# Rotated identities for the shifted window, late waits written first, fewer first idle products and a new order in several phases of a four-layer transformer kernel

## The chip, the cores and the metric

The kernel runs on the 8 cores of one Trainium2 chip. Every core runs the same program on its own input, one batch element of 128 tokens by 128 channels, and on the same weights. No core waits for another. The time is that of the slowest core in microseconds (us), and the figure for a kernel is the median of its runs.

A core has engines that run side by side, each with its own list of instructions: TensorE (PE: matrix products and transposes, the loading of its weights is listed as PEld), VectorE (DVE), ScalarE (ACT), GpSimd (POOL) and SyncE (SP), which here only issues transfers. An engine works its list in order, and waits where the list says so for a semaphore that another engine or a transfer counts up.

## The reference

Four layers follow each other. Layers 0 to 2 are transformer blocks whose normalised input is scaled and shifted by values computed from a condition vector; layer 3 attends to 64 prototypes and mixes three experts. In short:

```python
mod = silu(t_emb) @ ada_w + ada_b                  # shifts, scales, gates of a layer
h = ln(x) * (1 + scale) + shift                    # ahead of each attention and each MLP
# layer 0: self attention of 128 tokens; cross attention to 77 context tokens, masked; GELU MLP
# layer 1: self attention in windows, over tokens that are rolled:
qkv = roll(h @ w_qkv + b_qkv, -32, axis=1).reshape(B, 2, 64, 3, H, D)
attn = softmax(q @ k.T / sqrt(D)); o = roll(attn @ v, 32, axis=1)
x = x + (o @ w_so + b_so) * gate
# cross attention that keeps, for each query, the 16 highest of 77 scores:
top_s, top_i = top_k(scores, 16); attn = softmax(top_s)
x = x + (silu(a) * b @ w_m2 + b_m2) * gate   # gated MLP
# layer 2: self attention with rotary positions and a block mask; cross attention; tanh-GELU MLP
# layer 3: prototypes, router, three experts, gated output
```

Each attention has 16 heads of 8 channels.

## The kernel before

The stages of the four layers are numbered as phases: 0 self attention, 1 cross attention, 2 GELU MLP (layer 0); 3 window attention, 4 top-16 attention, 5 gated MLP (layer 1); 6 rotary self attention, 7 cross attention, 8 tanh-GELU MLP (layer 2); 9 prototypes and 10 experts (layer 3). A core holds its whole tile of 128 x 128 in one piece, so there is no loop over tiles; what is looped over are the phases, and in an attention the 16 heads in 4 chunks of 4 (`c` = 0 to 3). All of it is a chain: each phase needs the result of the one before.

A phase goes like this, with the lines of the profile. DVE takes the mean and variance of X (L1454, L1457, L1459), POOL raises the variance to the power of -1/2 (`rstd`, L541), DVE writes the normalised XN (L1465). TensorE transposes it by a product with the identity (L982), DVE applies scale and shift and writes HT (L1483). TensorE projects it to queries, keys and values (L993 to L1013), the copies of these set `q_ready` and `km_ready`; KM holds the keys laid out by head, so that one product gives the scores of several heads (L1055, in the window L1052). DVE takes the maximum of each row (L1602 to L1608), ACT the exponentials (L722, L726). TensorE transposes them (`transposes`, L1116; the last chunk in two halves by `transposes_last`, L1135), DVE or ACT copies them to PT, and TensorE multiplies by the values (`values`, L1160, in the window L1152). Meanwhile POOL and DVE add up the exponentials (`add_halves`, HALVED, TOTALS); DVE takes the reciprocal `rsum`, spreads it over the channels, and TensorE turns it (`turn_rsum`, L1168). ACT copies the value products to OT (L755), DVE multiplies OT by the turned row (ONT, L1704), and TensorE applies the output projection (`project_out`, L1195) onto a bank that already holds X and the bias (`carry_x` L1176, `add_bias` L1183). In an MLP two layers of products take the place of the attention (L1204, L1212).

Scale and shift of a layer come from the "columns": products of the condition with one block of 128 weights each (L870), which DVE reads into PRM (`read_cols`) in two operations, the sum with the bias (L1496) and one more for the scale (L1504). For phase 0 their weights are a transfer of their own, `w0_ada`.

In phase 3 the tokens are rolled by 32. HT is written in two pieces, of 96 and of 32 columns, so that it stands in rolled order; ONT is written in two pieces that roll back. In phase 4 DVE searches the 16 highest of each row in four steps per chunk half (`top_a`, `left_a`, `top_b`, `left_b`), while TensorE waits for steps of it (`searched`) and runs products of layer 3 that are due later (`hidden_cond_products`).

What sets the order: nothing is planned by a program. The list of each engine is the order in which the function for that engine calls its steps, phase by phase, with special lists for single phases. On TensorE there stand also "idle" products (`idle`, L852), 128 x 512 products of zeros into a bank that is free, whose number at each place is a table, IDLE; they compute nothing and keep TensorE busy. Where an instruction waits for two semaphores, the wait written first in the code is the one that the instruction itself carries in the built program, and the other becomes a semaphore instruction ahead of it.

## Time and profile before

| | us |
|---|---|
| median of 3 timed runs | 112.31 (112.31 to 112.41) |
| the profiled execution, its own time | 111.75 |
| its span on the slowest core (core 0) | 110.0 |
| spans of the other seven cores | 109.1 to 109.9 |
| TensorE busy, products / weight loads | 93.8 / 63.6 |
| DVE busy | 72.6 |
| ACT busy | 60.2 |
| POOL busy | 37.7 |

The profile is of one execution, recorded on the slowest core; times in it count from the start of the span. The spans are given for every core, and so is the mean clock granted to TensorE; the chain of waits is followed back from the last instruction and says what released each step. In the timeline a row gives start, duration, engine, line, operation, sizes and count, and in brackets how long the engine was idle before, and what it waited for. TensorE's share of busy time is the highest, and part of it are the idle products: 55 of them with 18.3 us.

### The profile page before, as it was taken

How to read it: one execution, taken by the hardware profiler on the slowest of the kernel's cores; microseconds unless marked ns; L12 is line 12 of the kernel's file. 1: busy time of each engine (PE TensorE's matmuls, PEld its weight loads, DVE VectorE, ACT ScalarE, POOL GpSimd, SP SyncE). 2: the span in 40 equal slices, each digit the busy share in tenths (PEclk: the TensorE clock that was granted, in tenths of full speed). 3: DMA queues.
4: the chain of work that ended last, by engine and by line, in shares of the span. 5: the costliest groups of instructions: out<-in, count | busy, mean ns of one | idle time of the engine just before them, and what ended most of it. 6: DMA issues, size and time to landing. Idle time of an engine off the chain costs nothing.

```text
span 110.0 us, 2166 instructions; the slowest of 8 cores (109.1 to 110.0 us)
## 1 busy us (share of the span) xinstructions
PE 93.8 (85%) x747; PEld 63.6 (58%) x747; DVE 72.6 (66%) x289; ACT 60.2 (55%) x188; POOL 37.7 (34%) x67
## 2 busy tenths in 40 slices
PE   6999788879899888999765899799689988996980
PEld 2365366357674546747533598364457656795970
DVE  6626984659353586489999658466974885553372
ACT  5604971177565795134467365655951393655760
POOL 8700796025201039503697040210994050201000
PEclk9999999999999999999999999999999999999999
DMA  4895999998300000000000000000000000000000
GB/s 88 161 261 158 305 333 329 369 310 296 140 0 6 0 0 0 0 6 0 0 3 3 0 0 0 6 0 0 0 0 6 0 3 0 0 0 0 6 0 27
DMA packets 2174, 7.74 MB, mean 70 GB/s; under 512 B 753, under 2 KB 1521, under 8 KB 1777
## 3 DMA queue, kind: packets, MB, share of 16 engines
q1 hardware_dynamic: 2016, 7.52, 22.2%
q8 instruction: 6, 0.10, 0.3%
q10 hardware_dynamic: 146, 0.07, 0.2%
q14 instruction: 6, 0.05, 0.1%
HBM read 7.53 MB, written 0.07 MB: 69 GB/s over the span
## 4 chain that ended last, share of the span: by engine, by line
PE 47%; ACT 18%; issue 13%; DVE 10%; POOL 9%; POOLq 1%; DVEq 0%; ACTq 0%
ACT E L722 9%; PE PS L852 8%; PE PS L1160 5%; ACT EC L722 5%; PE PS L1055 3%; POOL rstd L541 3%; PE PS L1135 3%; POOL taken L588 3%; PE PS L1195 3%; POOL EC L592 2%; PE PS L1212 2%; PE PS L1220 2%; PE PS L982 2%; PE PS L1204 2%; ACT HE L777 2%
## 5 line engine op out<-in xcount | busy, mean ns | idle before, releaser
L852 PE MATMUL PS<-zero_b 128*128 128x512 bf16 x55 | 18.3, 429 | 0.9 <-POOL zero_b L530 0.9
L541 POOL TENSOR_TENSOR rstd<-mean_var,minus_half 128x1 f32<-128x1 f32 x10 | 5.6, 563 | 26.1 <-DVE mean_var L1459 26.1
L722 ACT ACTIVATE E<-PS,MX 128x128 f32<-128x128 f32 (+1 forms) x44 | 11.4, 378 | 4.2 <-DVE MX L1602 3.1
L599 POOL TENSOR_TENSOR HS<-E 128x256 f32<-128x256 f32 (+1 forms) x9 | 5.7, 637 | 15.0 <-ACT E L722 15.0
L666 ACT ACT_TABLE_LOAD x8 | 10.3, 1283 | 0.1
L852 PEld LDWEIGHTS PS<-zero_b 128*128 128x128 bf16 x55 | 6.4, 125 | 6.0 <-issue 4.4
L1608 DVE TENSOR_REDUCE MX<-PS 128x4 f32<-128x308 f32 (+2 forms) x18 | 8.7, 531 | 1.7 <-PE PS L1055 0.7
L722 ACT ACTIVATE EC<-PS,MX 128x77 f32<-128x77 f32 x28 | 6.4, 367 | 4.8 <-DVE MX L1608 4.8
L671 ACT ACTIVATE X<-PS 128x128 f32<-128x128 f32 x9 | 2.5, 278 | 11.2 <-DVE stats L1457 11.2
L1465 DVE TENSOR_SCALAR XN<-X,mean_var,rstd 128x128 f32<-128x128 f32 x10 | 3.8, 384 | 7.1 <-POOL rstd L541 7.1
L1657 DVE COPY PT<-PS 128x512 f32<-128x512 f32 (+2 forms) x9 | 5.8, 653 | 1.8 <-PE PS L1116 1.7
L1457 DVE BATCH_NORM_STATS2 stats<-PS 128x6 f32<-128x128 f32 x9 | 2.7, 299 | 6.5 <-PE PS L1195 3.6
L599 POOL TENSOR_TENSOR HS<-EC 128x156 f32<-128x156 f32 x7 | 3.6, 514 | 9.7 <-ACT EC L722 9.7
L1116 PE MATMUL PS<-FIRST,EC 128*77 128x128 f32 x36 | 5.4, 279 | 1.6 <-POOL EC L592 1.2
L1116 PE MATMUL PS<-FIRST,E 128*128 128x128 f32 x30 | 5.1, 285 | 1.8 <-ACT E L722 1.8
L677 ACT ACTIVATE QT<-PS,FIRST 128x128 f32<-128x128 f32 x4 | 1.5, 368 | 9.1 <-PE PS L993 5.5
L1116 PEld LDWEIGHTS PS<-FIRST,EC 128*77 128x77 f32 x36 | 4.1, 147 | 3.2 <-DVE left_b L1634 1.7
L588 POOL TENSOR_SCALAR taken<-left_b 128x308 f32<-128x308 f32 (+1 forms) x4 | 3.5, 885 | 6.4 <-DVE left_b L1634 6.4
L1160 PE MATMUL PS<-PT,VC 77*32 77x128 f32 x96 | 4.3, 280 | 1.6 <-ACT PT L746 1.6
L739 ACT ACTIVATE E<-PS,MX 128x77 f32<-128x77 f32 x16 | 4.3, 322 | 2.1 <-DVE left_a L1622 2.1
L1116 PEld LDWEIGHTS PS<-FIRST,E 128*128 128x128 f32 x30 | 3.2, 141 | 3.8 <-ACT E L722 3.6
L746 ACT ACTIVATE PT<-PS 77x512 f32<-77x512 f32 (+2 forms) x9 | 5.2, 576 | 0.0
(253 smaller groups left out, 238.9 us busy)
## 6 DMA issues: line engine op xcount, KB each, us to landing
W<-in_w SPq DMA_DIRECT2D x1, 2052.5 KB, 22.8
W<-in_w SPq DMA_DIRECT2D x1, 1920.0 KB, 13.1
W<-in_w SPq DMA_DIRECT2D x1, 1600.0 KB, 17.2
W<-in_w SPq DMA_DIRECT2D x1, 832.0 KB, 7.5
W<-in_w SPq DMA_DIRECT2D x1, 256.0 KB, 5.7
W<-in_w SPq DMA_DIRECT2D x1, 192.0 KB, 4.1
W<-in_w SPq DMA_DIRECT2D x1, 128.0 KB, 3.5
TABLES<-in_tables SPq DMA_DIRECT2D x1, 128.0 KB, 13.0
```

Of the source, the lines that this page charges most:

```text
L541: pool.tensor_tensor(rstd[:, :], mean_var[:, 1:2], minus_half[:, :], ALU.pow).then_inc(rstd_done.sem, 1)
L588: pool.tensor_scalar(taken[:, c, 0:h1, :], left_b[:, c, 0:h1, :], 0.5 * REPLACED, None, ALU.is_le).then_inc(taken_ready.sem, 1)
L599: pool.tensor_tensor(HS[:, c, :, 0:m], exps_of(p, c, 0, m), exps_of(p, c, m, 2 * m), ALU.add).then_inc(half_sum.sem, 1)
L666: act.activation(table_probe[:, 3 + p:4 + p], table_probe[:, 0:1], func)
L722: ins = act.activation(dst[:, j, :], scores_at(p, c, j, j + 1), ACT.Exp, bias=MX[:, c, j:j + 1])
L739: ins = act.activation(E1[:, c, j, :], bank(c, j * NC, j * NC + NC), ACT.Exp, bias=MX[:, c, j:j + 1])
L746: act.activation(dst, src, ACT.Copy).then_inc(pt_ready[c].sem, 1)
L852: pe.matmul(bank(at, 0, 512), zero_b[:, :].broadcast_to([P, P]), zero_b[:, :].broadcast_to([P, 512]), start=True, stop=True)
L1116: ins = pe.transpose(bank(c, j * P, j * P + P, n), src[:, c, j, 0:n], ident)
L1160: ins = pe.matmul(PS[32 * j:32 * j + 32, BO, 0:P], values_of(vals, c, j)[0:n, :], PT[0:n, c, j, :], start=start, stop=stop, skip_group_che ...
L1608: dve.tensor_reduce(MX[:, c, :], bank(c, 0, CH * n).rearrange("p (h k) -> p h k", h=CH), AX.X, ALU.max, negate=True).then_inc(max_done.sem, 1)
L1657: dve.tensor_copy(dst, src).then_inc(pt_ready[c].sem, 1)
```

## The change

Eight things change, all of them without an effect on what is computed.

1. The tables of idle products: 7 instead of 14 at the start, none between the columns and the transpose of phase 0, 3 instead of 2 between that transpose and the projection, and others in other phases.
2. The start: the weights `w0_ada` are issued by ACT behind X instead of by SyncE; DVE clears V and one of three VC buffers before the statistics of phase 0, the other two behind phases 0 and 1; POOL clears VW, EC, key_terms and BEO only after XN of phase 0.
3. The columns of layers 0 and 1: `add_one_to_scales` prepares once, ahead of XN of phase 0, the bias and the bias plus one in ADB (four small operations), so that `read_cols` is one operation for them.
4. The window: `roll` and `unroll` are identities with rotated rows, kept in TABLES, which grows from 128 to 256 KB. The transposes of XN, of the exponentials and of the row sums use them; HT and ONT are written in one piece, and the value products read and write the queries of window 1 as two strips of 32 columns.
5. The waits: in `normalise`, `normalise_out`, `project_out`, the MLP, `select_last`, `roped` and the exponentials of phase 4 the two waits trade places.
6. TensorE's list in phases 0, 1, 3, 4, 6 and 7.
7. DVE's list: the conversion of masks stands behind XN of phase 1; in phase 4 the total of chunk 2 stands ahead of `select_last`, that of chunk 3 behind the halved totals.
8. Phase 7 uses the list of phases 0, 1 and 6 on ACT and that of phase 1 on DVE and POOL, with four instead of three half sums on POOL. `subtract_half` is new and called nowhere, since HALF_SUBTRACTED is empty.

```diff
-IDLE = {"start": 14, "cols": 2, "norm": {3: 1, 4: 1, 6: 1, 7: 1},
-        "modulate": {0: 2, 1: 3, 2: 3, 7: 0}, "maxima": {ROPE: 2, TOP: 2},
-        "scores": {1: 1, 4: 2, 6: 1}}
+IDLE = {"start": 7, "cols": 0, "norm": {3: 1, 4: 2, 7: 1},
+        "modulate": {0: 3, 1: 3, 2: 3, 7: 3, 8: 0}, "maxima": {ROPE: 2, SELF: 1, TOP: 16},
+        "scores": {1: 1, 4: 1}}
-HALVED = {0: 3, 1: 4, 3: 3, 6: 3, 7: 3}
-TOTALS = {0: 3, 1: 2, 3: 3, 4: 3, 6: 3, 7: 3}
+HALVED = {0: 3, 1: 4, 3: 3, 6: 3, 7: 4}
+TOTALS = {0: 3, 1: 2, 3: 3, 4: 3, 6: 3, 7: 2}
...
+        roll, unroll = TABLES[:, 2 * P:3 * P], TABLES[:, 3 * P:]
+        def queries_of(cols, win):
+            if win == 0:
+                return cols[:, SHIFT:P - SHIFT]
+            return cols.rearrange("p (t q) -> p t q", q=SHIFT)[:, 0:NCH:NCH - 1, :]
...
-            sp.dma_start(W[0][:, 0:W0_QKV], w_dram[0][:, 0:W0_QKV]).then_inc(loaded["w0_ada"], 16)
...
-            pool.memset(VW[:, :, :], 0.0).then_inc(consts_ready, 1)
-            pool.memset(EC[:, :, :, NC:NC + 1], 0.0).then_inc(consts_ready, 1)
-            pool.wait_ge(consts_ready, 3)
+            pool.wait_ge(consts_ready, 1)
...
                 if p == 0:
+                    pool.wait_ge(xn_ready.sem, xn_ready.count(p))
                     pool.memset(key_terms[:, :, :], 0.0)
                     pool.memset(BEO[:, :, :], 0.0).then_inc(more_cleared, 1)
+                    pool.memset(VW[:, :, :], 0.0).then_inc(consts_ready, 1)
+                    pool.memset(EC[:, :, :, NC:NC + 1], 0.0).then_inc(consts_ready, 1)
+                    pool.wait_ge(consts_ready, 3)
...
             act.dma_start(X[:, :], x).then_inc(loaded["x"], 16)
+            act.dma_start(W[0][:, 0:W0_QKV], w_dram[0][:, 0:W0_QKV]).then_inc(loaded["w0_ada"], 16)
...
-                pe.transpose(bank(BX, 0, P), XN[:, :], ident).then_inc(xnT_done.sem, 1)
+                if PHASES[p] == WINDOW:
+                    pe.wait_ge(loaded["tables"], 16)
+                pe.transpose(bank(BX, 0, P), XN[:, :], roll if PHASES[p] == WINDOW else ident).then_inc(xnT_done.sem, 1)
...
-                        for at in (0, WIN):
-                            ins = pe.matmul(PS[64 * i:64 * i + 64, BO, at:at + WIN],
-                                            values_of(VW[:, at // WIN, :], c, 2 * i, 2), PT[:, c, i, at:at + WIN],
+                        for win in range(2):
+                            ins = pe.matmul(queries_of(PS[64 * i:64 * i + 64, BO, 0:P], win),
+                                            values_of(VW[:, win, :], c, 2 * i, 2), queries_of(PT[:, c, i, :], win),
...
             def project_out(p):
+                pe.wait_ge(onT_ready.sem, onT_ready.count(p))
                 wait_setup(pe, folded, p)
-                pe.wait_ge(onT_ready.sem, onT_ready.count(p))
...
             def normalise(p):
+                dve.wait_ge(rstd_done.sem, rstd_done.count(p))
                 if p > 0:
                     dve.wait_ge(x_saved.sem, x_saved.count(p))
-                dve.wait_ge(rstd_done.sem, rstd_done.count(p))
...
-                pieces = [(0, SHIFT, P - SHIFT), (P - SHIFT, 0, SHIFT)] if kind == WINDOW else [(0, 0, P)]
-                for to, at, n in pieces:
-                    ins = dve.tensor_scalar(HT[:, to:to + n], bank(BX, at, at + n), scale, shift, ALU.mult, ALU.add)
+                ins = dve.tensor_scalar(HT[:, :], bank(BX, 0, P), scale, shift, ALU.mult, ALU.add)
...
+            def add_one_to_scales():
+                dve.wait_ge(loaded["first"], 16)
+                for l in range(2):
+                    at, n = (0, 4) if l == 0 else (4, 6)
+                    src = vcol(l, "ada", 0, n).rearrange("p (s j) -> p s j", j=2)
+                    dst = ADB[:, at:at + n].rearrange("p (s j) -> p s j", j=2)
+                    dve.tensor_copy(dst[:, :, 0], src[:, :, 0])
+                    dve.tensor_scalar(dst[:, :, 1], src[:, :, 1], 1.0, None, ALU.add).then_inc(adb_ready, 1)
...
+                if l < 2:
+                    if p == 0:
+                        dve.wait_ge(adb_ready, 2)
+                    dve.tensor_tensor(prm, set_cols(l, j0, j1).rearrange("p (s j) -> p s j", j=2),
+                                      ADB[:, 4 * l + j0:4 * l + j1].rearrange("p (s j) -> p s j", j=2),
+                                      ALU.add).then_inc(cols_read.sem, 1)
+                    return
...
             def normalise_out(p):
+                dve.wait_ge(rsum_turned.sem, rsum_turned.count(p))
                 dve.wait_ge(o_copied.sem, o_copied.count(p))
-                dve.wait_ge(rsum_turned.sem, rsum_turned.count(p))
-                pieces = [(SHIFT, 0, P - SHIFT), (0, P - SHIFT, SHIFT)] if PHASES[p] == WINDOW else [(0, 0, P)]
...
                         if p == 0:
                             transposes(p, 0)
                             transposes(p, 1)
+                            idle(1, BRSUM)
                             transposes(p, 2)
...
-                            carry_x(p)
                             turn_rsum(p)
+                            carry_x(p)
                             add_bias(p)
...
                         elif p == 7:
                             transposes(p, 0)
                             transposes(p, 1)
                             transposes(p, 2)
-                            values(p, 0)
                             transposes_last(p, 0)
                             transposes_last(p, 1)
+                            values(p, 0)
```

The list of TensorE at its start, before the change: L852 are the idle products, L870 the columns, L982 the transpose of XN, L995 the first product of the projection.

```order
L852 MATMUL PS<-zero_b 128x512 [waits zeros_ready]
L852 MATMUL PS<-zero_b 128x512 x13
L870 MATMUL PS<-silu_cond,W 128x1 [waits silu_ready,loaded_w0_ada,loaded_first]
L870 MATMUL PS<-silu_cond,W 128x1
L852 MATMUL PS<-zero_b 128x512 x2
L982 MATMUL PS<-FIRST,XN 128x128 [waits xn_ready]
L852 MATMUL PS<-zero_b 128x512 x2
L995 MATMUL PS<-HT,W 128x128 [waits loaded_w0_qkv,h_ready]
```

The same place after it, where L864 are the idle products, L882 the columns, L996 the transpose and L1009 the projection.

```order
L864 MATMUL PS<-zero_b 128x512 [waits zeros_ready]
L864 MATMUL PS<-zero_b 128x512 x6
L882 MATMUL PS<-silu_cond,W 128x1 [waits silu_ready,loaded_w0_ada,loaded_first]
L882 MATMUL PS<-silu_cond,W 128x1
L996 MATMUL PS<-FIRST,XN 128x128 [waits xn_ready]
L864 MATMUL PS<-zero_b 128x512 x3
L1009 MATMUL PS<-HT,W 128x128 [waits loaded_w0_qkv,h_ready]
```

Seven idle products are gone ahead of the columns and two ahead of the transpose; one is added ahead of the projection.

DVE from its last clearing of constants to HT of phase 0, before: BN_STATS and BN_AGGR are the statistics.

```order
L1446 MEMSET V 128x544
L1446 MEMSET VC 128x544 x3
L1454 BN_STATS stats<-X 128x6 [waits ones_ready,loaded_x]
L1459 BN_AGGR mean_var<-stats 128x2 [waits stats_done]
L1465 TENSOR_SCALAR XN<-X,mean_var,rstd 128x128 [waits rstd_done]
L1496 TENSOR_TENSOR PRM<-PS,FIRST 128x2 [waits cols_done]
L1504 TENSOR_SCALAR PRM<-PRM 128x1 [waits cols_sum]
L1483 TENSOR_SCALAR HT<-PS,PRM 128x128 [waits cols_read,xnT_done]
```

And after:

```order
L1439 MEMSET V 128x544
L1440 MEMSET VC 128x544
L1447 BN_STATS stats<-X 128x6 [waits ones_ready,loaded_x]
L1452 BN_AGGR mean_var<-stats 128x2 [waits stats_done]
L1486 COPY ADB<-FIRST 128x2 [waits loaded_first]
L1487 TENSOR_SCALAR ADB<-FIRST 128x2
L1486 COPY ADB<-FIRST 128x3
L1487 TENSOR_SCALAR ADB<-FIRST 128x3
L1458 TENSOR_SCALAR XN<-X,mean_var,rstd 128x128 [waits rstd_done]
L1502 TENSOR_TENSOR PRM<-PS,ADB 128x2 [waits adb_ready,cols_done]
L1476 TENSOR_SCALAR HT<-PS,PRM 128x128 [waits xnT_done,cols_read]
```

Two clearings are moved away, four small operations stand ahead of XN, and one of the two operations on PRM is gone.

TensorE in phase 4, before, from the end of the scores to the first value products: L944 are products of layer 3, L1116 with EC the transposes of chunk 0, L1160 its value products, and the names of the waits are steps of DVE's search.

```order
L1183 MATMUL PS<-ROWS1,ones_f 128x128
L852 MATMUL PS<-zero_b 128x512 x2
L852 MATMUL PS<-zero_b 128x512 [waits top_b,left_b_ready,left_a_ready,top_a]
L944 MATMUL PS<-FIRST,W3 128x1 [waits top_a]
...
L852 MATMUL PS<-zero_b 128x512 [waits left_b_ready]
L852 MATMUL PS<-zero_b 128x512 [waits top_a]
L1116 MATMUL PS<-FIRST,EC 77x128 [waits sel_ready,left_a_ready]
L1116 MATMUL PS<-FIRST,EC 77x128 x3
L852 MATMUL PS<-zero_b 128x512 [waits top_b]
L1160 MATMUL PS<-PT,VC1 32x128 [waits pt_ready0,left_b_ready]
```

And after, L956 being the products of layer 3, L1139 the transposes and L1185 the value products:

```order
L1208 MATMUL PS<-ROWS1,ones_f 128x128
L864 MATMUL PS<-zero_b 128x512 x16
L864 MATMUL PS<-zero_b 128x512 [waits left_a_ready]
L956 MATMUL PS<-FIRST,W3 128x1 [waits top_b]
...
L864 MATMUL PS<-zero_b 128x512
L864 MATMUL PS<-zero_b 128x512 [waits top_b]
L1139 MATMUL PS<-FIRST,EC 77x128 [waits sel_ready]
L1139 MATMUL PS<-FIRST,EC 77x128 x3
L956 MATMUL PS<-FIRST,W3 128x1 [waits left_a_ready]
L1185 MATMUL PS<-PT,VC1 32x128 [waits pt_ready0]
```

Sixteen idle products now stand in one block ahead of the first wait for the search, and fewer of them between its steps.

## Rows read from the trace of the kernel before

**Rows 1.** Cores: span and mean granted TensorE clock of three of the eight.
```profile
core 0: 110.0 us, clock 1.000
...
core 5: 109.9 us, clock 1.000
...
core 6: 109.1 us, clock 1.000
```

**Rows 2.** Chain of waits, core 0, first attention: start us, us, what.
```profile
0.88 5.48 PE PS L852 x14
...
8.94 1.47 PE PS L1055 x4
...
15.40 1.01 PE PS L1160 x32
```

**Rows 3.** Timelines of core 6 (TensorE) and core 5 (VectorE), first 9 us.
```profile
0.88 4.69 PE L852 MATMUL PS<-zero_b 128*128 128x512 bf16 x14 [0.88 <-POOL zero_b L530]
...
3.79 0.29 DVE L1454 BATCH_NORM_STATS2 stats<-X 128x6 f32<-128x128 f32 x1 [0.25 <-DMA X<-in_x]
```

**Rows 4.** Chain of waits again, core 0: row sums, output projection, idle products.
```profile
17.35 0.14 issue
...
20.08 0.65 PE PS L852 x3
...
27.90 0.30 DVE ONT L1704
...
28.24 0.49 PE PS L1195 x2
```

**Rows 5.** Timeline, core 0, start us, us, engine, line, operation, first 8 us.
```profile
1.14 0.42 SPq L512 DMA_DIRECT2D W<-in_w  x1
...
4.18 0.55 POOL L541 TENSOR_TENSOR rstd<-mean_var,minus_half 128x1 f32<-128x1 f32 x1 [0.48 <-DVE mean_var L1459]
...
4.77 0.70 DVE L1465 TENSOR_SCALAR XN<-X,mean_var,rstd 128x128 f32<-128x128 f32 x1 [0.74 <-POOL rstd L541]
...
6.20 0.50 PE L870 MATMUL PS<-silu_cond,W 128*128 128x1 f32 x4
...
7.77 0.49 PE L995 MATMUL PS<-HT,W 128*128 128x128 f32 x2
```

**Rows 6.** DMA issues of core 0: KB each, us from issue to landing.
```profile
W<-in_w SPq DMA_DIRECT2D x1, 192.0 KB, 4.1
...
W<-in_w SPq DMA_DIRECT2D x1, 128.0 KB, 3.5
...
X<-in_x ACTq DMA_DIRECT2D x1, 64.0 KB, 2.8
```

**Rows 7.** Timeline, core 0, phase 1, rstd and XN.
```profile
18.59 0.65 POOL L541 TENSOR_TENSOR rstd<-mean_var,minus_half 128x1 f32<-128x1 f32 x1 [0.89 <-DVE mean_var L1459]
...
19.35 0.35 DVE L1465 TENSOR_SCALAR XN<-X,mean_var,rstd 128x128 f32<-128x128 f32 x1 [0.39 <-POOL rstd L541]
```

**Rows 8.** Timeline, core 0, phase 3, gate products and HT.
```profile
35.35 0.81 PE L968 MATMUL PS<-W,silu_cond 128*128 128x384 f32 x2
...
35.55 0.59 DVE L1483 TENSOR_SCALAR HT<-PS,PRM 128x96 f32<-128x96 f32 x2 [0.42 <-PE PS L982]
```

**Rows 9.** Timeline, core 0, phase 4, HT.
```profile
46.76 0.41 DVE L1483 TENSOR_SCALAR HT<-PS,PRM 128x128 f32<-128x128 f32 x1
```

**Rows 10.** Timeline, core 0, phase 4, transposes, copy, search.
```profile
53.48 0.60 PE L1116 MATMUL PS<-FIRST,EC 128*77 128x128 f32 x4
...
55.16 0.59 ACT L746 ACTIVATE PT<-PS 77x512 f32<-77x512 f32 x1
...
58.19 0.39 DVE L1617 MAX8 top8a<-PS 128x8 f32<-128x77 f32 x2
```

**Rows 11.** Timeline, core 0, phase 6, masked keys.
```profile
73.50 0.92 DVE L1530 TENSOR_TENSOR KM<-k_roped,FIRST 128x256 f32<-128x256 f32 x2
```

**Rows 12.** Timeline, core 0, phase 7, value products of chunk 0.
```profile
90.34 0.43 PE L1160 MATMUL PS<-PT,VC 77*32 77x128 f32 x8
```

208 lines of the change are left out of this document (91 added, 117 removed).

## The prediction, made before the changed kernel had run

> **What bounds the kernel now.** I read the spans of the cores first, then the chain of waits, then the timeline of the places that the change touches. The profiled execution took 111.75 us, of which 110.0 us are the span of its slowest core, core 0; 1.75 us lie around the span. The three timed runs have a median of 112.31 us, 0.56 us more, so I work out a difference against the profiled execution and take it from 112.31.
>
> The spans differ by up to 0.9 us although all cores run the same program [rows 1]. The chain begins with the 14 idle products of TensorE, 5.48 us on core 0 [rows 2], but 4.69 us on core 6 [rows 3]: 0.79 us apart, nearly all of the 0.9. So the start of core 0 is bound by products that compute nothing. Three such products later take 0.65 us in the chain [rows 4], 0.22 each, which is 512 columns at 2.4 GHz; at 1.2 GHz one would take 0.43. Eleven at 0.43 and three at 0.22 make the 5.4 of core 0, eight and six the 4.7 of core 6: the rise came at about 5.5 on the one and 4.3 on the other. The granted clock column says 1.000 all the time [rows 1], so here the spacing tells the level and the column does not. Before the rise the engine had run nothing but these products.
>
> Everything else was ready earlier on core 0 [rows 5]: rstd was done at 4.73, XN started at 4.77; but the column products came at 6.20 and the first product of the projection at 7.77. The weights that the column products need were issued at 1.14 and took 3.5 us to land, 4.64 [rows 5, 6]. The rest of the kernel is a serial chain of eleven phases; each step of it waits for a semaphore, and there gaps of 0.04 to 0.14 us add up.
>
> **The start (phase 0).** 7 idle products go, and the 2 between columns and transpose; 1 more stands between transpose and projection. Seven products end at 0.88 + 7 x 0.427 = 3.87. DVE clears one value buffer before the statistics instead of three, but X landed at 3.5 (issue 0.72, 2.8 us [rows 6]), so this alone gives nothing. XN took 0.70 us with the pool engine's memset beside it and 0.35 in phase 1 [rows 5, 7]; the memsets now wait for XN, so XN ends at 4.77 + 0.35 = 5.12. The four small ADB operations stand ahead of XN, where DVE sat idle for 0.74 us until rstd [rows 5]; what they take beyond that, XN is late. The weight DMA moves from SyncE's queue to ScalarE's behind X and is issued at about the same 1.14, now beside the 192 KB of the projection: bounds 4.64 (no sharing) and 5.2 (192 KB took 4.1 us where 128 took 3.5 [rows 6], and both now share); I take 4.9. Columns end by 5.3; the transpose follows, PRM is one operation instead of two, HT is done near 6.0, its product could start at 6.05. The 3 idle products from about 5.5 take 0.65 to 1.28 us by level, so the projection starts at 6.15 to 6.6 instead of 7.77 [rows 5]. If the clock rises where it did on core 0 (5.5), that is 7.77 - 6.15 = **1.6 us less**. On core 5 X came 0.28 us later (statistics idle until 3.79 [rows 3]): 1.4. Three idle products between the transposes of this attention stand where TensorE waits for exponentials: nothing. VC1's memset stands where DVE waited for scores.
>
> The column says full speed, the spacing half: that row decides. The Trainium skill ("TensorE: Matmul & The Clock Gate", What's actually happening) says that the default state is throttled and activity releases it; by that rule fewer idle products can move the rise back, which is the first rival below. By the rule alone the 1.6 would shrink; by the row of core 6 it stays.
>
> SyncE's issue of one DMA is 0.42 us [rows 5], and that is what the other loads gain. The Trainium skill ("DMA: Bandwidth & Descriptors", Issuing engines are not separate DMA queues) says that a second issuing engine saves only this issue time, since the transfers interleave; by it the weights land no earlier, and my sum has them later.
>
> **Waits.** Where an instruction has two waits, the one written first is carried by the instruction and the other by a semaphore instruction ahead of it. Before, the late one was ahead: the output projection of phase 0 starts 0.14 us after ONT, as it does in phases 3 and 6, but that of phase 1, with one wait, 0.04 (28.20 to 28.24) [rows 4]. Three times 0.10 = **0.30**. For XN the gap after rstd is 0.11 (19.24 to 19.35), in phase 0 with one wait 0.04 (4.73 to 4.77) [rows 5, 7]. It is on the path in phases 1, 3, 5, 6, 8, 9, 6 x 0.06 = **0.36**; in 2, 4 and 7 TensorE is busy with setup until the transpose. ONT (o_copied first or rsum_turned first) cuts both ways, since either comes last: 0 in sum, within 0.15. Below nothing is possible too, if a wait that I take for early is late. If waits cost the same in either place, these 0.66 are nothing.
>
> **The other phases.** Phase 0's tail: the turn of the row sums moves ahead of carry_x (0.22), ONT starts at about 16.86 instead of 17.05 (17.35 less its 0.30 [rows 4]): **0.19**. Phase 1: the mask conversions leave rstd alone (0.65 against 0.55 in the rest [rows 7]): 0.10, of which 0.04 may be lost because HT now waits for them; **0.06**, and 0.07 at its ONT. Phase 3 (shifted window): the transpose with a rotated identity costs what the other did, HT is one operation (0.41) instead of 0.59, but the projection also stands behind the gate products, which end at 35.35 + 0.81 = 36.16, while HT ended at 36.14 [rows 8]: hidden, **0.02**. ONT in one piece saves 0.06. The value products have the same columns, half of them in two strips of 32: bounds 0 and 0.2 more, I take 0. TABLES is twice as large, but needed only near 35 [rows 8]: nothing.
> Phase 4 (top 16): one idle product more before the transpose, 0.22; HT waited until 46.76 for the second PRM operation, of which 0.11 are won back [rows 9]: **0.11 lost**. Then 17 idle products, 3.7 us from about 50, hold the transposes of chunk 0 until about 55.5 (53.48 before). ScalarE copies their result at 56.1 instead of 55.16, so the exponentials of the second half of chunk 2 end 0.7 later and those of the next at 58.2 instead of 58.15; DVE's search at 58.19 waits for these [rows 10]. 0.15 won at earlier searches is lost there: **0.05 lost**. The tail (total before select_last) comes out even.
> Phase 6: without the idle product the masks end 0.22 earlier, then KM is the last (73.50 + 0.46) [rows 11]: **0.11**. Its idle product ahead of the turn costs 0.08. Phase 7: transposes_last ahead of values(0) leaves TensorE idle for some 0.15 us from 90.34, which values(0) filled [rows 12]: **0.15 lost**, and the fourth POOL half sum puts the row sums level with it; HT gains 0.05. Phase 8's idle product stood beside HT: nothing.
>
> Sum: 1.6 + 0.30 + 0.36 + 0.19 + 0.06 + 0.07 + 0.08 - 0.16 + 0.03 - 0.10 = 2.43 for core 0; core 5 starts with 1.4 and becomes the slowest, 109.9 - 2.2 = 107.7, so the slowest core goes from 110.0 to 107.7. That makes the profiled execution 109.45 instead of 111.75. 112.31 - 2.3 is 110.0; since two of the phases' terms may be worth nothing I take 2.2: **110.1 us**.
>
> **Rivals.** *The clock rises late.* TensorE now runs seven products, is idle for about 1 us, then runs with holes. For: the same level needed unbroken products on every core. Against: core 6 rose after about 3.4 us of them, and what follows 4.9 is again nearly dense. If the rise falls into the scores (about 9 us), projection starts at 6.6, its three products and the first scores take twice their time (0.43, 0.35 more), and the second maximum is 0.4 us earlier than the 10.4 of before (8.94 + 1.47 [rows 2]) instead of 1.6. Time: 112.31 - 0.4 - 0.8 = 111.1.
> *The order of the waits is worth nothing.* For: the gaps are modelled ends of instructions. Against: they are the same 0.14 and 0.04 each time. 110.1 + 0.6 = 110.7.
> *Slower: the clock stays low through the whole first attention.* Then the scores take 2.9 us instead of 1.47, and the second maximum, from a projection at 6.6, comes 0.75 later than before; the value products, 1.01 us at the end of the phase [rows 2], take 1.0 more. 112.31 + 0.75 + 1.0 - 0.8 = 113.3. It decides when the rise falls behind the second maximum, about 11.2 us: there 0.75 lost and the 0.8 of the other terms balance.
> *The products in phase 4 hold the search.* From 55.5 on each further tenth of their end is a tenth lost; with slower products (0.24 each) 0.4 us more: 110.5. It lies in the likeliest case's own range.
>
> **How the numbers follow.** Forecast as summed 0.62; late clock 0.16; waits worth nothing 0.13; low clock throughout 0.05; nothing won because other losses of phases 4 and 7 and of the DMA eat it 0.04. Least: the full 1.6 with 0.4 more in phases 1 to 9, 109.4. Most: the late clock with 0.3 lost in phase 4, 111.5. A difference under 0.2% (0.22 us) cannot be told from none. Faster 0.92, same 0.02, slower 0.06.
>
> **What would show it.** The first projection product near 6.2 and the seven products ending near 3.9; the spans of the cores closer together than 0.9; XN in 0.35 us in phase 0; gaps of 0.04 instead of 0.14 ahead of the output projection, and of 0.10 after rstd; transposes of phase 4's chunk 0 near 53 in its own time. The forecast is wrong if products behind 6 us still stand 0.43 us apart, if the weights land behind 5.5, or if DVE's search in phase 4 has a hole over 0.3 us.

## The result, and the profile after

The changed kernel takes 117.51 us (median of 4 runs, 116.04 to 118.37) against 112.31: slower. The ratio to the kernel before is 1.0397, 95% interval 1.0372 to 1.0422; it rests on two further runs, 116.66 and 116.90 us, because in each of the four one die was over 1% slower than the other at a lower clock, and so it is smaller than the quotient of the medians, 1.046. Forecast were 110.1 us, in a range of 109.4 to 111.5.

| | before | after |
|---|---|---|
| time of the profiled execution, us | 111.75 | 116.04 |
| span of the slowest core | 110.0 (core 0) | 114.2 (core 2) |
| spans of the other cores | 109.1 to 109.9 | 109.4 to 114.2 |
| TensorE busy, products / weight loads | 93.8 / 63.6 | 97.9 / 67.5 |
| DVE / ACT / POOL busy | 72.6 / 60.2 / 37.7 | 71.4 / 60.4 / 38.2 |

The list of cores of the changed kernel, to be read against [rows 1]: span and mean granted TensorE clock.

```profile
core 0: 114.0 us, clock 0.955
...
core 2: 114.2 us, clock 0.940
core 3: 109.4 us, clock 1.000
core 4: 113.7 us, clock 0.955
...
core 6: 109.8 us, clock 0.984
core 7: 114.2 us, clock 0.955
```

Before, all cores ran at 1.000 and lay 0.9 us apart. Now they fall into two groups: cores 0, 1, 2, 4 and 7 at 113.7 to 114.2 us with a clock of 0.94 to 0.955, and cores 3, 5 and 6 at 109.4 to 110.9. A mean clock over the whole span says that there is a stretch at half of it, not where. That is what the windows are for. Core 0 of the changed kernel, columns: window, its length, TensorE busy (instructions), granted clock, share of the DMA engines, GB/s.

```profile
58.00:60.00 2.00, 1.13 (x13) 1.00 0.02 4
60.00:61.00 1.00, 1.00 (x13) 1.00 0.00 0
61.00:62.00 1.00, 0.90 (x9) 0.63 0.00 0
62.00:70.00 8.00, 7.28 (x34) 0.50 0.00 0
...
71.00:72.00 1.00, 1.00 (x8) 0.75 0.00 0
```

The clock is 1.00 until 61 us, 0.50 from 62 to 71 (that is 1.2 GHz instead of 2.4), and back during the 72nd us. The five slow cores all show this, from 59 or 61 us and for about 10 us, and the other three do not. It lies over the end of phase 4 and most of phase 5, which on core 0 runs from 65.37 to 74.51 us; phase 6 is at full speed again. What it costs is seen from one XN to the next, since each of the phases 0 to 9 has one. Within one kernel the cores agree to 0.03 us except where the clock fell:

| XN to XN, us | before, core 0 | after, core 3 | after, core 0 |
|---|---|---|---|
| phase 1 | 10.69 | 10.75 | 10.75 |
| phase 2 | 4.74 | 4.69 | 4.68 |
| phase 3 | 11.04 | 10.58 | 10.58 |
| phase 4 | 18.65 | 18.83 | 19.70 |
| phase 5 | 5.94 | 5.93 | 9.15 |
| phase 6 | 13.83 | 13.79 | 13.79 |
| phase 7 | 10.50 | 10.58 | 10.58 |
| phase 8 | 4.75 | 4.67 | 4.67 |
| phases 9 and 10, to the end of DVE's last addition | 8.52 | 8.53 | 8.53 |

On core 0 the fall costs 0.87 us in phase 4 and 3.22 in phase 5, 4.1 in all; on the five cores it is 3.6 to 4.2. Outside of it the changed kernel is 0.3 us faster between the second XN and that last addition (88.35 us on core 3 against 88.66), though phase 4 is slower even where nothing falls.

Now what TensorE ran before the fall. Timeline of core 0 of the changed kernel from 50 us (start, duration, line and operation, count, idle time before and what ended it); L864 are the idle products, L1139 and L1159 transposes, L1185 value products.

```profile
50.03 3.88 PE L864 MATMUL PS<-zero_b 128*128 128x512 bf16 x17
...
55.35 0.38 PE L864 MATMUL PS<-zero_b 128*128 128x512 bf16 x1
...
57.21 0.66 PE L1139 MATMUL PS<-FIRST,EC 128*77 128x128 f32 x4
58.74 0.66 PE L1139 MATMUL PS<-FIRST,EC 128*77 128x128 f32 x4 [0.87 <-POOL EC L598]
...
61.00 1.18 PE L1185 MATMUL PS<-PT,VC 77*32 77x128 f32 x8
```

And the kernel before in the same stretch of the phase: its idle products (L852), and the two products that end its longest pauses.

```profile
55.89 0.42 PE L1160 MATMUL PS<-PT,VC 77*32 77x128 f32 x8 [1.60 <-ACT PT L746]
56.25 0.61 PE L852 MATMUL PS<-zero_b 128*128 128x512 bf16 x2
...
57.13 0.60 PE L852 MATMUL PS<-zero_b 128*128 128x512 bf16 x2
58.94 0.63 PE L1116 MATMUL PS<-FIRST,EC 128*77 128x128 f32 x4 [1.21 <-POOL EC L592]
59.41 0.60 PE L852 MATMUL PS<-zero_b 128*128 128x512 bf16 x2
```

Between the first value products of phase 4 and the last the kernel before runs six idle products (1.3 us at 0.22 each), the changed kernel none. Its last one ahead of the stretch stands at 55.35, and the clock falls at 61; the next, behind the last value products, comes too late (on core 1 at 61.99, when the clock is already low). Its longest pause in the stretch is 0.87 us.

The start too went otherwise. Core 2 of the changed kernel, TensorE: L882 are the columns, L1009 is the first product of the projection, L1069 are the scores.

```profile
0.88 2.98 PE L864 MATMUL PS<-zero_b 128*128 128x512 bf16 x7 [0.88 <-POOL zero_b L539]
6.32 0.58 PE L882 MATMUL PS<-silu_cond,W 128*128 128x1 f32 x4 [2.46 <-DMA W<-in_w]
...
6.91 1.43 PE L864 MATMUL PS<-zero_b 128*128 128x512 bf16 x3
8.13 0.63 PE L1009 MATMUL PS<-HT,W 128*128 128x128 f32 x2
...
9.65 1.51 PE L1069 MATMUL PS<-KM,QT 32*128 32x256 f32 x10
```

The seven products end at 3.86, as forecast, and then TensorE waits 2.46 us for the weights. The three idle products behind take 1.43 us, so the clock is low for most of them; the projection starts at 8.13, and on the eight cores between 7.32 and 8.38. Before it was 7.77 on core 0 [rows 5] and 6.98 to 7.78 on all. The DMA rows of the same core answer to [rows 6]:

```profile
W<-in_w SPq DMA_DIRECT2D x1, 192.0 KB, 4.4
W<-in_w ACTq DMA_DIRECT2D x1, 128.0 KB, 5.1
```

The 128 KB that the columns need take 5.1 us instead of the 3.5 of core 0; on the eight cores 3.9 to 5.1 instead of 2.4 to 3.7.

### The profile page after: what moved, and what is told of

Read it like the earlier page. It is cut to its first block, busy times and chain, and to the rows that moved or that the text cites. A ratio compares the mean times of both kernels' runs of the same rounds, so it can differ in the third digit from the quotient of the medians.

```text
span 114.2 us, 2144 instructions; the slowest of 8 cores (109.4 to 114.2 us)
## 1 busy us (share of the span) xinstructions
PE 97.9 (86%) x742; PEld 67.5 (59%) x742; DVE 71.4 (62%) x285; ACT 60.4 (53%) x189; POOL 38.2 (33%) x68
## 4 chain that ended last, share of the span: by engine, by line
PE 44%; ACT 18%; issue 12%; DVE 10%; POOL 9%; DMA 4%; POOLq 1%; ACTq 1%; DVEq 0%
ACT E L741 9%; PE PS L1185 5%; DMA W<-in_w 4%; PE PS L864 4%; PE PS L1159 3%; ACT EC L741 3%; POOL taken L594 3%; PE PS L1069 3%; PE PS L1220 3%; PE PS L1229 2%; POOL EC L598 2%; PE PS L882 2%; POOL rstd L547 2%; PE PS L1245 2%; DVE MX L1615 2%
## 5 line engine op out<-in xcount | busy, mean ns | idle before, releaser
L864 PE MATMUL PS<-zero_b 128*128 128x512 bf16 x50 | 16.4, 435 | 0.9 <-POOL zero_b L539 0.9
L864 PEld LDWEIGHTS PS<-zero_b 128*128 128x128 bf16 x50 | 5.6, 117 | 6.3 <-issue 3.2
L1139 PE MATMUL PS<-FIRST,EC 128*77 128x128 f32 x36 | 5.4, 282 | 1.3 <-POOL EC L598 0.9
L1476 DVE TENSOR_SCALAR HT<-PS,PRM 128x128 f32<-128x128 f32 x8 | 3.3, 410 | 4.1 <-PE PS L996 4.0
L1139 PEld LDWEIGHTS PS<-FIRST,EC 128*77 128x77 f32 x36 | 4.0, 147 | 2.7 <-POOL EC L598 1.1
L1185 PE MATMUL PS<-PT,VC 77*32 77x128 f32 x96 | 4.8, 286 | 0.7 <-ACT PT L765 0.6
L882 PE MATMUL PS<-silu_cond,W 128*128 128x1 f32 x20 | 2.8, 253 | 2.5 <-DMA W<-in_w 2.5
```

What stands on the lines that cost most here:

```text
L864: pe.matmul(bank(at, 0, 512), zero_b[:, :].broadcast_to([P, P]), zero_b[:, :].broadcast_to([P, 512]), start=True, stop=True)
L882: ins = pe.matmul(set_cols(l, j, j + 1), wt, condition(l), start=True, stop=True)
L1139: ins = pe.transpose(bank(c, j * P, j * P + P, n), src[:, c, j, 0:n], unroll if PHASES[p] == WINDOW else ident)
L1185: ins = pe.matmul(PS[32 * j:32 * j + 32, BO, 0:P], values_of(vals, c, j)[0:n, :], PT[0:n, c, j, :], start=start, stop=stop, skip_group_che ...
```

## The experiments

All times are medians in us. For short, "phase 4's list" is TensorE's list from the scores of phase 4 to its end, with the idle products ahead of it.

**Phase 4's list as before, all else changed.** Beside the tables, the lines of phase 4 from the first wait for the search to the turn of the row sums are those of the kernel before.

```diff
-        "norm": {3: 1, 4: 2, 7: 1},
+        "norm": {3: 1, 4: 1, 7: 1},
-        "maxima": {ROPE: 2, SELF: 1, TOP: 16},
-        "scores": {1: 1, 4: 1}}
+        "maxima": {ROPE: 2, SELF: 1, TOP: 2},
+        "scores": {1: 1, 4: 2}}
...
```

> The changed kernel with TensorE's list of phase 4 as it was before (2 idle products behind the scores, the old waits and idle products between the steps of the search, 1 idle product ahead of the transpose, 2 ahead of the scores); the start and all else stay changed. Theory 1 (the clock falls at 61 us because the new list has no wide product between 55.4 and 61 us): no core shows a granted clock under 1 between 55 and 75 us, the spans lie at 109 to 111 as on the three cores of the changed kernel that had no fall, the time is 111.5 to 112.7. Theory 2 (the fall comes from the start, whose clock rises late, and would come wherever the engine pauses later): falls on half of the cores stay, spans of 114, the time is 116 to 118.

112.36 (111.48 to 112.92, 10 runs), ratio 1.0003, interval 0.9976 to 1.003. No core shows a low clock between 12 and 107 us. The loss is gone; it came with the list of phase 4, not with the start.

**Phase 4's list new, all else as before.** The same lines, put into the kernel before.

```diff
-        "norm": {3: 1, 4: 1, 6: 1, 7: 1},
+        "norm": {3: 1, 4: 2, 6: 1, 7: 1},
-        "maxima": {ROPE: 2, TOP: 2},
+        "maxima": {ROPE: 2, TOP: 16},
...
```

> The kernel before with nothing but the new list of phase 4 (16 idle products in a block, 2 ahead of the transpose, 1 ahead of the scores). Theory 1: several cores fall to half the clock near 61 us for about 10 us and take 4 to 5 us longer; the time is 116 to 117.5. Theory 2: no core falls, the time is 112.3 to 112.7.

116.75, ratio 1.0413 (1.039 to 1.0435). Seven of eight cores fall at 58 to 60 us. One part of the change alone brings all of the loss.

**Idle products put back into the new list.** Six more, behind the transposes of chunks 1 and 2.

```diff
                         transposes(p, 1)
+                        idle(2, BSET)
+                        idle(2, BSET)
                         transposes(p, 2)
+                        idle(2, BSET)
                         values(p, 1)
```

> The changed kernel with 6 more idle products in phase 4, 4 between the transposes of chunks 1 and 2 (where TensorE waited 0.87 us) and 2 behind those of chunk 2; the block of 16 stays. Theory 1: no fall or a rare one, the time is 111.7 to 113. A third theory (the block of 17 wide products in a row brings the fall, as more work and not less): the falls stay, 116 to 118.

112.86 (111.82 to 113.12), ratio 1.0075 (1.0052 to 1.0098). No core falls in phase 4 or 5. The block of 16 stayed, so it is not what brings the fall; more products at the end of the phase take it away.

**The kernel before without six idle products.** The same six that the changed kernel lacks are taken out of the kernel before, with nothing else moved.

```diff
                         searched(left_a_ready, 5)
-                        idle(2, BSET)
                         searched(top_b, 5)
                         transposes(p, 1)
...
                         searched(top_a, 6)
-                        idle(1, BSET)
                         searched(left_a_ready, 6)
                         searched(top_b, 6)
-                        idle(1, BSET)
...
                         transposes(p, 2)
-                        idle(1, BSET)
                         searched(top_b, 7)
-                        idle(1, BSET)
```

> The kernel before without the 6 idle products that stand in phase 4 between the first value products and the second (2 ahead of the transposes of chunk 1, 2 between those of chunks 1 and 2, 2 behind chunk 2); no block of 16, all else as before. Theory 1 (without wide products in the last 5 us of phase 4 the clock falls, whatever the order is): several cores fall to half the clock between 57 and 62 us for about 10 us, 116 to 117.5. Rival (it takes the new order too, or the block of 16 wide products ahead of it): no fall, 112.0 to 112.4.

116.36, ratio 1.034 (1.0301 to 1.0379). All eight cores fall, between 56 and 60 us, for 10 to 14 us. TensorE on core 4 of this kernel, where the clock falls at 58:

```profile
54.43 0.38 PE L852 MATMUL PS<-zero_b 128*128 128x512 bf16 x1
...
56.76 0.66 PE L1116 MATMUL PS<-FIRST,EC 128*77 128x128 f32 x4
59.45 1.11 PE L1116 MATMUL PS<-FIRST,EC 128*77 128x128 f32 x4 [2.03 <-POOL EC L592]
...
61.07 1.14 PE L1135 MATMUL PS<-FIRST,EC 128*77 128x128 f32 x4
```

The same four transposes take 0.66 us at 56.76 and 1.11 at 59.45. So six products that compute nothing, some 1.3 us of TensorE's time beside waits, are worth 4.1 us (112.26 against 116.36). Taking them out also makes the pauses longer: 2.03 us here where it was 1.21. The changed kernel shows that this is not needed for a fall, since its pauses are shorter than those of the kernel before. That the missing products bring the loss is shown; what it is in such a stretch that the clock answers to is not.

**The start of before too.** Phase 4's list and the start as before (14, 2 and 2 idle products, the first weights issued by SyncE); what is left of the change are the waits, the window and the other phases.

```diff
-IDLE = {"start": 7,
-        "cols": 0,
+IDLE = {"start": 14,
+        "cols": 2,
-        "modulate": {0: 3, 1: 3, 2: 3, 7: 3, 8: 0},
+        "modulate": {0: 2, 1: 3, 2: 3, 7: 3, 8: 0},
...
+            sp.dma_start(W[0][:, 0:W0_QKV], w_dram[0][:, 0:W0_QKV]).then_inc(loaded["w0_ada"], 16)
-            act.dma_start(W[0][:, 0:W0_QKV], w_dram[0][:, 0:W0_QKV]).then_inc(loaded["w0_ada"], 16)
```

> The changed kernel with phase 4's list of before, and the start as before too: 14 idle products, 2 behind the columns, 2 ahead of the projection, the first weights issued by SyncE. Theory 1: no fall anywhere; the start takes what it took before (first projection product near 7.8), and what is left are the waits and the other phases, which I had put at 0.9 us less in sum: 111.3 to 111.9. If the wait order is worth nothing: 112.0 to 112.4.

111.29 (111.19 to 111.37), ratio 0.9924 (0.9906 to 0.9942). The rest of the change is worth 1.0 us, near the 0.9 expected. The new start costs 1.07 against this one. Its idle products also show how much chance there is in a start: on core 1 the 14 take 6.16 us, on core 5 they take 4.55.

**Which half of the new start?** Two kernels stand between the first experiment and the last one. The first experiment with 7 idle products kept and the weights from SyncE:

```diff
+            sp.dma_start(W[0][:, 0:W0_QKV], w_dram[0][:, 0:W0_QKV]).then_inc(loaded["w0_ada"], 16)
-            act.dma_start(W[0][:, 0:W0_QKV], w_dram[0][:, 0:W0_QKV]).then_inc(loaded["w0_ada"], 16)
```

> The changed kernel with phase 4's list of before and the first weights issued by SyncE again; the 7 idle products stay (no 2 behind the columns, 3 ahead of the projection). It stands between a_top_before (weights issued by ScalarE, 112.36) and c_start_top_before (14 products and SyncE, 111.29). Theory A (the late weights are what costs): they land in 3.5 us instead of 5.0, at 4.6, the columns start at 4.7 to 5.3 on every core, the first projection product at 6.3 to 7.1, the time is 111.0 to 111.5. Theory B (the few idle products cost, through the clock): the weights land early too, but several cores run the projection and scores at half the clock or fall to it between 7 and 11 us, and the slowest core is no better: 111.9 to 112.5.

111.12 (110.44 to 111.67), ratio 0.9892 (0.9866 to 0.9919). And with 14 idle products and the weights from ScalarE:

```diff
-IDLE = {"start": 7,
-        "cols": 0,
+IDLE = {"start": 14,
+        "cols": 2,
-        "modulate": {0: 3, 1: 3, 2: 3, 7: 3, 8: 0},
+        "modulate": {0: 2, 1: 3, 2: 3, 7: 3, 8: 0},
```

> The changed kernel with phase 4's list of before and 14, 2 and 2 idle products at the start as before, but the first weights still issued by ScalarE. Theory A: it loses what a_top_before lost, 112.0 to 112.5, with a wait for the weights ahead of the columns. Theory B: the 14 products end at 5.4 to 7.0, later than the weights land, so their late landing is hidden; like c_start_top_before, 111.2 to 111.6.

111.29 (one of six runs at 116.86), ratio 0.9911 (0.9898 to 0.9925). So neither half costs anything alone: 14 products end behind the late weights and hide them, and behind 7 products the early weights leave a wait of at most 1.0 us (columns from 3.84 to 4.92). Together they cost 1.1 to 1.2 us (112.36 against 111.29 and 111.12). Fewer idle products did not bring the 1.6 us that I forecast either. With 7 products and SyncE the projection starts at 6.30 to 7.29 us on the eight cores, with 14 and SyncE at 6.91 to 8.52; but from there to ONT of phase 0 it takes 9.07 to 10.66 us with 7 products and 9.08 to 9.09 on every core with 14, because the clock still stays low or falls on some cores. Core 5 of the kernel with 7 products and SyncE, the slowest:

```profile
0.88 3.05 PE L864 MATMUL PS<-zero_b 128*128 128x512 bf16 x7 [0.88 <-POOL zero_b L540]
...
5.61 0.81 PE L864 MATMUL PS<-zero_b 128*128 128x512 bf16 x3
7.29 0.77 PE L1009 MATMUL PS<-HT,W 128*128 128x128 f32 x2 [0.86 <-DMA W<-in_w]
...
8.94 2.17 PE L1069 MATMUL PS<-KM,QT 32*128 32x256 f32 x10
```

The three idle products at 5.61 take 0.81 us, the high clock; then TensorE waits 0.86 us for the projection's weights (the bracket), and the scores take 2.17 us instead of the 1.47 of [rows 2]: the clock, granted at 0.5 from 7 to 14 us on this core, had fallen again.

**Queue or sharing?** Why do the weights land late from ScalarE? On top of the kernel with 7 products and both first transfers of weights on SyncE, the 192 KB of the projection go to ScalarE, so that both are issued at one moment, the other way round than in the changed kernel.

```diff
             sp.dma_start(W[0][:, 0:W0_QKV], w_dram[0][:, 0:W0_QKV]).then_inc(loaded["w0_ada"], 16)
-            sp.dma_start(W[0][:, W0_QKV:W0_GATES], w_dram[0][:, W0_QKV:W0_GATES]).then_inc(loaded["w0_qkv"], 16)
...
             act.dma_start(X[:, :], x).then_inc(loaded["x"], 16)
+            act.dma_start(W[0][:, W0_QKV:W0_GATES], w_dram[0][:, W0_QKV:W0_GATES]).then_inc(loaded["w0_qkv"], 16)
```

> e_start7_sp (111.12 us) with the two first transfers of weights on different issuers the other way round: SyncE issues the 128 KB of the columns at 1.15 and ScalarE the 192 KB of the projection behind X at about the same time. In the changed kernel ScalarE's 128 KB landed 0.1 to 0.7 us after the 192 KB that SyncE issued at the same moment, 3.9 to 5.1 us after their issue, against 2.4 to 3.7 on SyncE ahead of the 192 KB. If the sharing costs (two transfers issued at once finish at once, whoever issues them): the 128 KB land after 3.9 to 5 us here too, and the time is 111.8 to 112.5. If it is ScalarE's place behind X: they land after 2.4 to 3.7, the projection's weights a little later or as now, and the time is 110.9 to 111.3.

111.87 (111.10 to 112.45, and one of twelve runs at 116.54), ratio 0.9965 (0.9945 to 0.9985). DMA rows of core 0:

```profile
W<-in_w ACTq DMA_DIRECT2D x1, 192.0 KB, 4.6
W<-in_w SPq DMA_DIRECT2D x1, 128.0 KB, 4.5
```

On the eight cores the 128 KB land after 2.9 to 4.5 us, always 0.1 to 0.4 us less than the 192 KB, and after 3.8 on average. With both on SyncE it was 2.4 to 3.7, on average 3.2; with the 128 KB on ScalarE it was 4.5 on average in the changed kernel and 4.0 and 3.9 in the two other kernels of this section with that issue. The time lies where sharing put it, the landings between the two expectations. So the sharing brings the larger part of the lateness. A smaller part from ScalarE's place is not excluded: there the 128 KB land 0.1 to 0.7 us behind the 192 KB (once 1.3), from SyncE ahead of them. That it was the 0.42 us between SyncE's two issues [rows 5] that let the small transfer through first fits this, but no run varied it. The Trainium skill ("DMA: Bandwidth & Descriptors", Issuing engines are not separate DMA queues) says that transfers of two issuers interleave, and landings 0.1 to 0.4 us apart agree with it.

**The order of the waits alone.** The kernel before with the eight places where two waits trade places, for example:

```diff
+                dve.wait_ge(rstd_done.sem, rstd_done.count(p))
                 if p > 0:
                     dve.wait_ge(x_saved.sem, x_saved.count(p))
-                dve.wait_ge(rstd_done.sem, rstd_done.count(p))
...
+                pe.wait_ge(onT_ready.sem, onT_ready.count(p))
                 wait_setup(pe, folded, p)
-                pe.wait_ge(onT_ready.sem, onT_ready.count(p))
```

> The kernel before with nothing but the order of the waits of the change (XN, ONT, output projection, MLP, select_last, rotary, exponentials of phase 4, HT). If each late wait that is written first saves 0.06 to 0.10 us as forecast (0.30 for the output projections of phases 0, 3, 6 and 0.36 for XN): 111.5 to 111.8. If the order is worth nothing: 112.2 to 112.4. From the distances between the XN of c_start_top_before, where phases 2 and 8 are 0.07 and 0.08 shorter than before and phases 6 and 7 are -0.06 and +0.07, I expect between: 111.7 to 112.0.

111.64 against 112.30, ratio 0.9942 (0.993 to 0.9955): 0.66 us less, the sum of the prediction. In the traces it is 0.07 from the first projection product to ONT of phase 0 (9.21 against 9.28), 0.13 from there to the next XN (2.16 against 2.30), and from XN to XN 0.04 in phase 1, 0.07 in 2, 0.09 in 3, 0.24 in 4, 0.07 in 6 and in 8, nothing in 5 and 9, and 0.02 lost in 7. The rows of the changed kernel, core 3, end of phase 0:

```profile
16.96 0.29 DVE L1709 TENSOR_TENSOR ONT<-PS,OT 128x128 f32<-128x128 f32 x1 [0.63 <-ACT OT L774]
...
17.31 0.49 PE L1220 MATMUL PS<-WG0so,ONT 128*128 128x128 f32 x2
...
18.44 0.55 POOL L547 TENSOR_TENSOR rstd<-mean_var,minus_half 128x1 f32<-128x1 f32 x1 [0.57 <-DVE mean_var L1452]
19.03 0.35 DVE L1458 TENSOR_SCALAR XN<-X,mean_var,rstd 128x128 f32<-128x128 f32 x1 [0.67 <-POOL rstd L547]
```

ONT ends at 17.25 and the output projection starts at 17.31, 0.06 later where it was 0.14 [rows 4]; XN starts 0.04 behind rstd, where it was 0.11 [rows 7].

**The window.** The kernel with phase 4's list and the start as before, and the window attention with plain identities: beside the lines shown, HT and ONT are written in two pieces, the value products take slices of 64 queries, and the other transposes use the plain identity.

```diff
-                pe.transpose(bank(BX, 0, P), XN[:, :], roll if PHASES[p] == WINDOW else ident).then_inc(xnT_done.sem, 1)
+                pe.transpose(bank(BX, 0, P), XN[:, :], ident).then_inc(xnT_done.sem, 1)
...
```

> c_start_top_before with the window attention as before: plain identities, HT and ONT in two pieces, value products of whole windows (TABLES keeps its 256 KB). From the prediction's sum the window is worth 0.08 us: 111.3 to 111.45. Rival: phase 3 takes 0.46 us less from XN to XN in c_start_top_before than before, and if most of that is the window, it is 111.55 to 111.8, with phase 3 back at about 10.9.

111.50 against 111.29 (taken on another chip); both ratios are 0.9924, so the times alone do not tell it from nothing. The trace does: phase 3 takes 10.83 us here and 10.57 with the rotated identities, 0.26, of which I had forecast 0.08. Another 0.12 of phase 3 (10.95 in the kernel with the waits alone) comes from neither; what brings it was not run. Rows of core 0 of the changed kernel in phase 3 show why:

```profile
35.65 0.81 PE L980 MATMUL PS<-W,silu_cond 128*128 128x384 f32 x2
35.85 0.41 DVE L1476 TENSOR_SCALAR HT<-PS,PRM 128x128 f32<-128x128 f32 x1 [0.42 <-PE PS L996]
...
36.31 0.49 PE L1009 MATMUL PS<-HT,W 128*128 128x128 f32 x2
```

HT ends at 36.26 and the projection starts at 36.31, while the gate products, by the row, end at 36.46. The projection did not wait for them: the end of a matmul row is modelled, and the next product can start before it. HT was the bound on both sides, and its 0.18 counted in full.

**The lists of phases 1 and 7 as before.** On top of the kernel with phase 4's list and the start as before; the value products of chunk 0 in both phases and the lists of phase 7 on ACT, DVE and POOL go back too.

```diff
-                    normalise(p)
                     if p == 1:
                         convert_masks()
+                    normalise(p)
...
-HALVED = {0: 3, 1: 4, 3: 3, 6: 3, 7: 4}
-TOTALS = {0: 3, 1: 2, 3: 3, 4: 3, 6: 3, 7: 2}
+HALVED = {0: 3, 1: 4, 3: 3, 6: 3, 7: 3}
+TOTALS = {0: 3, 1: 2, 3: 3, 4: 3, 6: 3, 7: 3}
...
```

> c_start_top_before with the lists of phases 1 and 7 as before (mask conversion ahead of XN, values of chunk 0 behind the last transposes in phase 1 and ahead of them in phase 7, three half sums in phase 7). From XN to XN phase 1 took 10.75 us with the new lists and 10.66 with the old, phase 7 10.57 against 10.52 (c_start_top_before and g_waits_only), so 0.14 us less: 111.1 to 111.2. From the prediction (phase 1 gains 0.06, phase 7 loses 0.10) it would be 0.04 less, 111.2 to 111.3.

111.14 (111.02 to 111.15), ratio 0.9903 (0.9886 to 0.992), 0.15 below c_start_top_before; the intervals overlap, so again the traces have to tell. Phase 1 takes 10.64 us instead of 10.75, phase 7 takes 10.51 instead of 10.57; on the other hand ONT of phase 0 to XN of phase 1 takes 2.16 instead of 2.07, since the mask conversion lies beside rstd again.

**A version that beats both.** Phase 4, phases 1 and 7 and the issue of the weights as before; the waits, the window and the other phases new; 9 idle products at the start, 1 behind the columns, 3 ahead of the projection.

```diff
-IDLE = {"start": 7,
-        "cols": 0,
+IDLE = {"start": 9,
+        "cols": 1,
```

> e_start7_sp with the lists of phases 1 and 7 as before, 9 instead of 7 idle products at the start and 1 behind the columns. The 9 end at 4.7, when the first weights land (4.6), so TensorE no longer waits up to 1 us for them, and the clock no longer falls between 7 and 13 us on single cores. 110.6 to 110.9, with runs closer together than the 110.44 to 111.67 of e_start7_sp. Rival: each further product only delays the columns by 0.43 us on the cores whose clock rises late: 111.1 to 111.4.

109.72 (109.59 to 110.72), ratio 0.9793 (0.9764 to 0.9822), a larger gain than expected. How much of it is the 9 products and how much the one behind the columns was not run apart. Core 0 of it:

```profile
0.88 4.02 PE L875 MATMUL PS<-zero_b 128*128 128x512 bf16 x9 [0.88 <-POOL zero_b L540]
...
6.00 0.82 PE L875 MATMUL PS<-zero_b 128*128 128x512 bf16 x3
6.75 0.49 PE L1020 MATMUL PS<-HT,W 128*128 128x128 f32 x2
...
7.92 1.43 PE L1080 MATMUL PS<-KM,QT 32*128 32x256 f32 x10 [0.23 <-ACT QT L688]
```

TensorE runs on from the ninth product into the columns at 4.69, the three idle products take 0.82 us at the high clock, and the projection starts at 6.75, a full microsecond ahead of [rows 5]. Seven cores reach ONT of phase 0 at 15.4 to 16.1 us, against 16.3 to 17.05 before. The eighth, core 4, started its columns only at 5.14 and ran its projection, up to 9 us, at the low clock; it made this the slowest of the six runs.

## Why the prediction was wrong, step by step

**Phase 4.** This is the step that failed. The prediction weighed the 17 idle products only for what they delay ("hold the transposes of chunk 0 until about 55.5", 0.05 lost), and never asked what the idle products that go were there for. It thought of the clock for the start alone. The six that go between the later steps of the search cost 3.6 to 4.2 us on each core that falls. The delay itself was under-sized too: the transposes start at 55.57, as worked out, but without a fall phase 4 takes 18.83 us with the new list and 18.40 with the old, 0.43, where I had 0.05 for the block and 0.11 for the product ahead of the transpose. That it would be slower stood on record as a rival with 0.05 of the chance, but for another place, the first attention, and with 113.3 us.

**What was on the page for it.** In the kernel before, phase 4 has pauses of 1.60 and 1.21 us in TensorE and no fall; in the changed one the longest before the fall is 0.87, and the fall comes. Neither the pauses nor the busy time gave the warning: in the five us from the first value products TensorE is busy for 3.89 us on core 0, 3.88 on core 3, which does not fall, and 3.79 in the kernel before. The Trainium skill ("TensorE: Matmul & The Clock Gate", HAM oscillation — how this bites in real kernels) lays a fall of the clock to idle gaps between bursts of products. The kernel without the six products could be read that way (pauses of 1.59 and 2.03 us on core 4, busy for 2.98 of the five us on core 0), the changed one can't: its gaps are the shorter ones. The measurement decides: the idle products between the gaps made the difference. What the chip counts, these runs do not tell.

**The start.** Forecast were 1.6 us less at the first projection product. Measured are 0.3 to 0.6 us more there (7.32 to 8.38 against 6.98 to 7.78), and 0.7 to 1.4 more at ONT of phase 0 (16.96 to 18.46 against 16.26 to 17.05). Two terms missed. The weights: I took 4.9 us for their landing with 5.2 as the upper bound, because 192 KB had taken 4.1; but 320 KB were on the way together, and they landed at 5.2 to 6.3. The clock: the forecast let it rise at 5.5 on core 0, and it rose only in the scores; where it had risen by the time of the columns (cores 2 and 6), it fell again at 7 us, behind a wait for the weights of 2.46 and 1.94 us. Both were signs that the prediction had named for being wrong: products 0.43 us apart behind 6 us, and weights behind 5.5. A clock that rises late was the first rival. I gave it 0.16 and priced it at 111.1, 1.0 above the forecast, with weights on time; late weights and late clock together make the kernel with phase 4's old list 112.36.

**The waits.** 0.66 forecast, 0.66 measured, but partly in other places, so the equal sum is luck. What a faster XN gives shows in the stretch that ends with it. Output projection and XN of phase 1 together gave 0.13 where 0.16 stood; the output projections of phases 3 and 6 gave 0.09 and 0.07 for 0.10 each; XN of phases 3 and 9 gave 0.07 each for 0.06. XN of phases 6 and 8 gave nothing, though the gap behind rstd shrank to 0.04 there too. The stretch of phase 4, which ends with XN of phase 5, gave 0.24 where 0.06 stood. I had looked at the two waits I could see in the chain and left select_last and the exponentials of the search aside; which of them brings it was not run.

**The other phases.** XN of phase 0 takes 0.35 us instead of 0.70 [rows 5] now that POOL's memset waits for it, as forecast. The Trainium skill ("SBUF — State Buffer", Who interferes with whom) says that a DVE instruction in a two-port mode and a GpSimd instruction shut each other out of one shared pair of ports, and 0.35 instead of 0.70 agrees; but the core then waited for weights, so it gained nothing. Phase 0's tail: from the first projection product to ONT the kernel with 14 products and SyncE takes 9.08 us against 9.28, of which the waits are 0.07; so the turned order is worth 0.13, for 0.19 forecast. Rstd beside the moved mask conversions: 0.55 instead of 0.65, right. That gain of 0.10 ahead of XN of phase 1 is lost again in the phase itself, which takes 0.11 longer with its new list; 0.13 had been forecast for both. Window: 0.08 forecast, 0.26 measured. Phase 6: its list gave nothing, for 0.03 forecast. Phase 7: 0.10 loss forecast, 0.07 measured.

Sum for core 0: 0.52 later at ONT of phase 0 (17.57 against 17.05), 0.22 won from there to XN, 4.09 lost by the fall, 0.31 won elsewhere, 4.1 in all; its span went from 110.0 to 114.0.

## What to carry to other kernels

Before taking idle products out, ask of each whether it stands in for a wait that the clock would not survive, and price that (here some 4 us a core), not only the 0.2 us it takes. The mean granted clock of each core is the first line to read after such a change, and windows tell the place. When two changes touch one start, run each alone: 7 products and the new issuer were harmless apart and cost 1.1 to 1.2 us together.

## What the runs showed of the hardware

- A fall lasts 10 to 14 us on every core that had one in phase 4 (61 to 71 us and 59 to 69 in the changed kernel, 58 to 71 on core 4 without the six products), and goes on in phase 5, although TensorE is busy there for 7.28 of 8 us (core 0, 62 to 70).
- It is a matter of chance core by core: with the new list five to seven of eight cores fell in a profiled execution, without the six products all eight. As the slowest of 8 cores counts, every timed run of these kernels was slow: 115.31 us at the least.
- The rise at the start is as uneven: 14 idle products took from 4.55 to 6.16 us on the cores of one execution.
- Two transfers of 128 and 192 KB issued at one moment ended within 0.4 us of each other where SyncE issued the smaller, and within 0.7 in the changed kernel, where ScalarE did; the smaller took 2.9 to 5.1 us. Issued 0.42 us ahead of the larger by one engine, it took 2.4 to 3.7 us before and in the kernel with 7 products.
- The wait that an instruction carries itself costs 0.04 to 0.06 us behind the event, the one that stands ahead of it 0.11 to 0.14. Swapping the two in eight places gave 0.66 us over this kernel.
